# Two PSUM banks for the routed down projection, and the expert's number read ahead of the wait

## The chip, the cores and the metric

One core of one Trainium2 chip runs the whole program. The metric is the device time in microseconds. Its engines work side by side and meet only at semaphores: TensorE (matmuls, with its weight loads on a row of their own), VectorE, ScalarE, GpSimd and SyncE, the last of which only issues transfers here.

## What is computed

A decoder layer on 2048 tokens of width 256: self attention, cross attention to a context, and a mixture of experts with a shared expert. Each adds to the residual. The change lies in the mixture. Cut to that, the reference is:

```python
def _L0_ffn_ref(x, gate_w, expert_up_w, expert_down_w, shared_up_w, shared_down_w):
    xt = x.reshape(-1, H)                       # 2048 x 256
    cw = _combine_weights(xt, gate_w)           # 4 of 16 experts per token, from 2 of 4 groups
    out = jnp.zeros_like(xt)
    for e in range(E):                          # E = 16
        a = _swiglu(xt @ expert_up_w[e].T)      # 256 -> 2 x 176 -> 176
        out = out + cw[:, e:e + 1] * (a @ expert_down_w[e].T)
    out = out + _swiglu(xt @ shared_up_w.T) @ shared_down_w.T
    return out.reshape(Bq, Sq, H)
x = x + _L0_ffn_ref(_layernorm(x, axis=-1), ...)
```

## The kernel before

The tokens go through attention, gate and shared expert in tiles of 128. On the way each token's row (256 values, its number, 16 weights) is scattered into a DRAM tensor `routed`, once for each of its four experts, so that each expert's rows lie together. A table `tabT` is then built: for each of `RT` = 79 tiles of 128 rows, the first row and the expert's number.

The routed stage runs over these 79 tiles, `t` counting them and `k` being `t` modulo `RING` = 8. It is written as a first ring of eight tiles in straight line, a hardware loop over eight rings, and a last ring of seven tiles in straight line. What each engine does for a tile is fixed by its program order:

- SyncE (L384 to L386) loads the rows of tile t + 8 into the ring buffer `xg[k]`, after the sum of tile t has landed (`added`). While it works through the tiles 8 to 23 it also writes a block of padding rows for each of the 16 experts (L391).
- TensorE, in `ring` (L1626 on), for tile t: reads the expert's number of tile t + 1 (`expert`, L1595); turns the rows of tile t + 1 (`rows_in`, two transposes, L1226); down projection of tile t - 1 (`down`, L1613); turns the gated product of tile t (`gated_T`, L1620); up projection of tile t + 1 (`up`, L1604). Each projection is in float32 and shows as four matmuls.
- ScalarE: silu of the gate half (L734), copy of the turned rows (L730), copy of the turned product (L738).
- VectorE: gated product of tile t (`gated`, L1189), then `weighted` for tile t - 1 (L1192 to L1194): it takes the down projection out of PSUM, multiplied by each row's weight for this expert, into `y[k]`, one of eight buffers. The weight's column is found with the expert's number, which VectorE reads from `tabT` into a register (L1193).
- GpSimd (L526, L527) adds `y[k]` to one of two DRAM accumulators, even tiles to one, odd tiles to the other. It waits for `y_done` and for the sum two tiles back to have landed.

The buffers in PSUM are banks: `SB[0]` holds the up projection, `SB[1]` the down projection, `SB[2]` the turned product, `B4` the turned rows. `SB[3]` isn't used in this stage. `down` waits for `aT_ev` (the copy by ScalarE of its operand) and, from the second tile on, for `y_done`: the weighted product of the tile before it, which has to be out of `SB[1]`.

At the end the two accumulators are read back and added to the residual (L1216), and the result is written.

Of the kernel before, what the change touches and what calls it, by code (L numbers as in the profile page):

```python
# [16 lines left out]
ALU = mybir.AluOpType  # L17
# [8 lines left out]
D = 256  # L26
# [6 lines left out]
E, TOPK, GROUPS, TOPG = 16, 4, 4, 2  # L33
# [10 lines left out]
RING = 8  # L44
RT = (TOK * TOPK + E * (P - 1)) // P
RINGS = -(-RT // RING)
LAST = RT - (RINGS - 1) * RING
# [12 lines left out]
def decoder_kernel(nc, x, ctxT, pos, wk, wv, bk, bv, wo, bo, xwq, xwk, xwv, xwout, xbout, gate, upw, downw,  # L60
                   supw, sdownw, identity, identity_b, head_mask, inject_rows, before, rope_freq, region_base, iota_e,
                   token_ids, pad_rows, tile_ids, ones_f, ones_b, out):
    with ExitStack() as ctx:
        def sb(name, shape, dt=F32):
            return ctx.enter_context(nc.sbuf_tensor(name, shape, dt))
# [11 lines left out]
        SB = [scores[:, 512 * k:512 * k + 512] for k in range(4)]  # L77
# [29 lines left out]
        down_s = sb("down_s", [HALF_I, E, 2, D])  # L107
# [93 lines left out]
        tabT = sb("tabT", [1, 2, P], I32)  # L201
# [3 lines left out]
        y = [cosT[:, D * k:D * k + D] for k in range(RING)]  # L205
        probT_flat = probT[:].rearrange("p c q -> p (c q)")
        xg = [(sinT, probT_flat)[k % 2][:, ROW * (k // 2):ROW * (k // 2) + ROW] for k in range(RING)]
# [3 lines left out]
        aT = xn2T[0:HALF_I, :].rearrange("p (c q) -> p c q", c=2)  # L211
# [60 lines left out]
        def first(t):  # L272

            return isinstance(t, int) and t == 0
# [476 lines left out]
        def _(dve):  # L751
# [437 lines left out]
                dve.tensor_tensor(act_, sil, SB[0][:, INTER:2 * INTER], op=ALU.mult).then_inc(S["a_done"], 1)  # L1189

            def weighted(t, k):
                dve.wait_ge(S["dn_done"], t + 1)  # L1192
                e = dve.value_load(tabT[0:1, 1, bass.ds(t, 1)], min_val=0, max_val=E - 1)  # L1193
                dve.tensor_scalar(y[k], SB[1][:, 0:D], xg[k][:, bass.ds(e + (D + 1), 1)], None, ALU.mult).then_inc(S["y_done"], 1)  # L1194

            for k in range(RING):
                gated(k)
                if k:
                    weighted(k - 1, k - 1)
            with dve.Fori(1, RINGS - 1) as g:  # L1200
                for k in range(RING):
                    gated(g * RING + k)
                    weighted(g * RING + k - 1, (k - 1) % RING)
            for k in range(LAST):
                gated(RT - LAST + k)
                weighted(RT - LAST + k - 1, (k - 1) % RING)
# [13 lines left out]
        def _(pe):  # L1220
# [373 lines left out]
            def expert(t):  # L1594
                return pe.value_load(tabT[0:1, 1, bass.ds(t, 1)], min_val=0, max_val=E - 1)  # L1595

            def rows_in(t, k, g):
                pe.wait_ge(S[f"xg_in{k}"], (g + 1) * 16)
                transpose2(B4, xg[k]).then_inc(S["xTp_done"], 1)

            def up(t, e):
                pe.wait_ge(S["xgT_ev"], t + 1)
                for h in range(C2):
                    last = pe.matmul(SB[0][:, 0:2 * INTER], xgT[:, h * P:h * P + P],  # L1604
                                     up_s[:, bass.ds(e, 1), h, :].rearrange("p a n -> p (a n)"), start=h == 0, stop=h == 1)
                last.then_inc(S["up_done"], 1)

            def down(t, e):
                pe.wait_ge(S["aT_ev"], t + 1)
                if not first(t):  # L1610
                    pe.wait_ge(S["y_done"], t)
                for h in range(2):
                    last = pe.matmul(SB[1][:, 0:D], aT[:, h, :], down_s[:, bass.ds(e, 1), h, :].rearrange("p a n -> p (a n)"),  # L1613
                                     start=h == 0, stop=h == 1)
                last.then_inc(S["dn_done"], 1)

            def gated_T(t):
                pe.wait_ge(S["a_done"], t + 1)
                for h in range(2):
                    last = pe.transpose(SB[2][0:HALF_I, h * P:h * P + P], act_[:, h * HALF_I:h * HALF_I + HALF_I], ident[:])  # L1620
                last.then_inc(S["aTp_done"], 1)

            def held_expert(k):
                return pe.snap(e_of[k], min_val=0, max_val=E - 1)

            def ring(g, is_first, is_last):  # L1626


                for k in range(LAST if is_last else RING):
                    t = g * RING + k  # L1630
                    more_tiles = not (is_last and k == LAST - 1)
                    if more_tiles:
                        pe.reg_add(e_of[(k + 1) % 4], expert(t + 1), 0)
                        rows_in(t + 1, (k + 1) % RING, g + (1 if k == RING - 1 else 0))
                    if not (is_first and k == 0):
                        down(t - 1, held_expert((k - 1) % 4))
                    gated_T(t)
                    if more_tiles:
                        up(t + 1, held_expert((k + 1) % 4))
                if is_last:  # L1640
                    down(RT - 1, held_expert((LAST - 1) % 4))

            rows_in(0, 0, 0)
            pe.reg_add(e_of[0], expert(0), 0)
            up(0, held_expert(0))
            ring(0, True, False)
            with pe.Fori(1, RINGS - 1) as g:
                ring(g, False, False)
            ring(RINGS - 1, False, True)


# [62 lines left out]
```

## Time and profile before

| | us |
|---|---|
| median of 3 runs | 611.58 |
| lowest and highest | 610.72, 611.6 |
| the profiled execution | 610.19 |
| its span on the core | 608.4 |
| mean granted clock of TensorE, as a share of 2.4 GHz | 0.972 |

| engine | busy us in the span |
|---|---|
| TensorE, matmuls | 526.4 |
| TensorE, weight loads | 411.2 |
| VectorE | 361.4 |
| GpSimd | 277.9 |
| ScalarE | 261.1 |

The span is one execution from its first to its last record, a little shorter than the time of that execution. Line numbers are those of the kernel before. A row of the timeline gives the start, the duration, and in brackets how long the engine sat idle before it and what ended that. Matmuls are pipelined, and the ends of their records are modelled: the starts are what can be relied on. Rows of a group (x4) are merged. SPq stands for SyncE's issue of a transfer, and DVEq for an instruction of VectorE's sequencer that does no work on data.

### The profile page before, as it was taken

How to read it: one execution, taken by the hardware profiler on the slowest of the kernel's cores; microseconds unless marked ns; L12 is line 12 of the kernel's file. 1: busy time of each engine (PE TensorE's matmuls, PEld its weight loads, DVE VectorE, ACT ScalarE, POOL GpSimd, SP SyncE). 2: the span in 40 equal slices, each digit the busy share in tenths (PEclk: the TensorE clock that was granted, in tenths of full speed). 3: DMA queues.
4: the chain of work that ended last, by engine and by line, in shares of the span. 5: the costliest groups of instructions: out<-in, count | busy, mean ns of one | idle time of the engine just before them, and what ended most of it. 6: DMA issues, size and time to landing. Idle time of an engine off the chain costs nothing. (4 is left out here: it accounts for less than half of the span.)

```text
span 608.4 us, 17843 instructions
## 1 busy us (share of the span) xinstructions
PE 526.4 (87%) x6242; PEld 411.2 (68%) x6243; DVE 361.4 (59%) x1291; ACT 261.1 (43%) x728; POOL 277.9 (46%) x274
## 2 busy tenths in 40 slices
PE   2267989999999999999989758999999999999930
PEld 1146778888888888888867645666766666676720
DVE  4726888888988889888885862323232332323325
ACT  2264445665556655557544403333333333333310
POOL 1422215644456444465344352555556555565640
PEclk9999999999999999999999979999999999999975
DMA  8711211332312322223243124878656656666569
GB/s 258 236 65 34 64 57 48 100 92 73 96 49 96 96 79 90 62 80 101 73 152 107 39 74 87 158 135 157 105 93 104 98 98 98 100 101 98 85 122 335
DMA packets 57013, 63.79 MB, mean 105 GB/s; under 512 B 7793, under 2 KB 51057, under 8 KB 56817
## 3 DMA queue, kind: packets, MB, share of 16 engines
q1 hardware_dynamic: 42208, 42.50, 23.7%
q0 software_dynamic: 14448, 19.31, 19.9%
q8 instruction: 45, 0.74, 0.5%
q10 hardware_dynamic: 288, 1.05, 0.5%
q14 instruction: 24, 0.19, 0.1%
HBM read 34.61 MB, written 28.23 MB: 103 GB/s over the span
## 5 line engine op out<-in xcount | busy, mean ns | idle before, releaser
L1604 PE MATMUL scores<-up_s,xn1T 128*128 x316 | 106.6, 460 | 0.7 <-ACT xn1T L730 0.7
L527 POOL DMA_INDIRECT acc<-cosT,sinT x40 | 62.5, 1563 | 62.9 <-DVE cosT L1194 48.2
L1613 PE MATMUL scores<-down_s,xn2T 88*128 x316 | 88.8, 403 | 2.4 <-DVE cosT L1194 1.8
L527 POOL DMA_INDIRECT acc<-cosT,probT x39 | 60.8, 1558 | 40.5 <-DVE cosT L1194 34.0
L490 POOL TENSOR_TENSOR kT<-kr,ks 128x256 f32<-128x256 f32 x16 | 11.6, 727 | 133.8 <-DVE ks L1092 133.8
L1613 PEld LDWEIGHTS scores<-down_s,xn2T 88*128 88x128 f32 x316 | 53.5, 189 | 21.7 <-issue 15.7
L1604 PEld LDWEIGHTS scores<-up_s,xn1T 128*128 128x128 f32 x316 | 53.7, 190 | 17.6 <-issue 0.9
L738 ACT ACTIVATE xn2T<-scores 88x256 f32<-88x256 f32 x79 | 30.0, 380 | 73.3 <-PE scores L1620 73.3
L1194 DVE TENSOR_SCALAR cosT<-scores,sinT 128x256 f32<-128x256 f32 x40 | 19.3, 484 | 59.3 <-PE scores L1613 56.1
L734 ACT ACTIVATE xn<-scores 128x176 f32<-128x176 f32 x79 | 25.1, 318 | 64.6 <-PE scores L1604 64.6
L1194 DVE TENSOR_SCALAR cosT<-scores,probT 128x256 f32<-128x256 f32 x39 | 18.9, 484 | 56.4 <-PE scores L1613 56.4
L1189 DVE TENSOR_TENSOR xn<-xn,scores 128x176 f32<-128x176 f32 x79 | 26.7, 338 | 39.0 <-ACT xn L734 38.9
L550 ACT ACTIVATE lnv<-mv 128x1 f32<-128x1 f32 x48 | 9.5, 199 | 92.1 <-DVE mv L755 90.8
L1313 PE MATMUL scores<-xn3T_all,sup_s 128*128 128x128 f32 x360 | 44.5, 281 | 2.3 <-POOL xn3T_all L460 2.3
L1313 PEld LDWEIGHTS scores<-xn3T_all,sup_s 128*128 128x128 f32 x360 | 42.8, 196 | 2.5 <-POOL xn3T_all L460 2.4
L477 POOL DMA_INDIRECT routed<-xrow,sloti x32 | 31.4, 982 | 21.2 <-DVE sloti L893 13.8
L477 POOL DMA_INDIRECT routed<-prob,sloti x32 | 31.3, 977 | 20.8 <-DVE sloti L893 12.7
L1085 DVE TENSOR_REDUCE mS<-scores 128x16 f32<-128x1024 f32 x32 | 38.5, 1213 | 0.9 <-PE scores L1276 0.9
L1252 PE MATMUL scores<-qT,kblk 32*128 32x64 f32 x1024 | 32.2, 273 | 0.9 <-DVE mS L1085 0.8
L730 ACT ACTIVATE xn1T<-bank 128x256 f32<-128x256 f32 x79 | 30.4, 385 | 5.9 <-PE bank L1226 5.9
L1350 PE MATMUL bank<-xn2T,xwq_s 128*128 128x128 f32 x256 | 31.6, 277 | 1.4 <-ACT xn2T L631 1.4
L1252 PEld LDWEIGHTS scores<-qT,kblk 32*128 32x128 f32 x1024 | 30.0, 186 | 3.3 <-DVE mS L1085 1.9
(219 smaller groups left out, 1151.5 us busy)
## 6 DMA issues: line engine op xcount, KB each, us to landing
up_s<-in_upw SPq DMA_DIRECT2D x16, 352.0 KB
sinT<-routed SPq DMA_DIRECT2D x40, 136.5 KB, 2.5
probT<-routed SPq DMA_DIRECT2D x39, 136.5 KB, 2.6
acc<-zeros SPq DMA_DIRECT2D x34, 128.0 KB
down_s<-in_downw SPq DMA_DIRECT2D x16, 176.0 KB
routed<-pad SPq DMA_DIRECT2D x17, 136.5 KB, 3.2
xn3T_all<-acc SPq DMA_DIRECT2D x4, 512.0 KB, 6.2
out<-xres SPq DMA_DIRECT2D x4, 512.0 KB, 4.2
```

Of the source, the lines that this page charges most:

```text
L477: pool.indirect_dma_start(routed, bass.IndirectOffsetOnAxis(ap=sloti[t % 2][:, k:k + 1], axis=0), xrow[t % 2], None).then_inc(S[f"scattere ...
L527: pool.indirect_dma_start(acc[k % 2], bass.IndirectOffsetOnAxis(ap=xg[k][:, D:D + 1].bitcast(I32), axis=0), y[k], None, compute_op=ALU.add ...
L730: act.activation(xgT[:], B4[:, 0:D], ACT.Copy).then_inc(S["xgT_ev"], 1)
L738: act.activation(aT.rearrange("p c q -> p (c q)"), SB[2][0:HALF_I, 0:2 * P], ACT.Copy).then_inc(S["aT_ev"], 1)
L1085: dve.reduce_max(mS[:, 2 * h:2 * h + 2, :], scores[:, 1024 * h:1024 * h + 1024] .rearrange("p (r h k) -> p r h k", r=2, k=SEQ), AX.X).then ...
L1189: dve.tensor_tensor(act_, sil, SB[0][:, INTER:2 * INTER], op=ALU.mult).then_inc(S["a_done"], 1)
L1194: dve.tensor_scalar(y[k], SB[1][:, 0:D], xg[k][:, bass.ds(e + (D + 1), 1)], None, ALU.mult).then_inc(S["y_done"], 1)
L1252: last = pe.matmul(SB[r_][:, o:o + SEQ], kblk[g, f, s_, 2 * j:2 * j + 2, :].rearrange("p h k -> p (h k)"), qT[g, f, q], start=f == 0 and j ...
L1313: last = pe.matmul(bank[:, j * P:j * P + P], sup_s[:, h, v, j * P:j * P + P], xn3T_all[:, t, h * P:h * P + P], start=h == 0, stop=h == 1)
L1350: last = pe.matmul(B6[:, o:o + P], xwq_s[:, h, v, f * P:f * P + P], xn2T[:, h * P:h * P + P], start=h == 0, stop=h == 1)
L1604: last = pe.matmul(SB[0][:, 0:2 * INTER], xgT[:, h * P:h * P + P], up_s[:, bass.ds(e, 1), h, :].rearrange("p a n -> p (a n)"), start=h == ...
L1613: last = pe.matmul(SB[1][:, 0:D], aT[:, h, :], down_s[:, bass.ds(e, 1), h, :].rearrange("p a n -> p (a n)"), start=h == 0, stop=h == 1)
```

## The change

Two things change, both in the routed stage.

The down projection of ring position k goes to bank `SB[1 + 2 * (k % 2)]`: even positions to `SB[1]` as before, odd ones to `SB[3]`. `down` gets k as an argument. It now waits for `y_done` to reach t - 1, the weighted product two tiles back, which was the last to read its bank, and the first two tiles don't wait at all. `weighted` reads the bank of its k.

In `weighted`, the read of the expert's number from `tabT` stands ahead of the wait for `dn_done`, where it stood behind it.

```diff
             def weighted(t, k):
+                e = dve.value_load(tabT[0:1, 1, bass.ds(t, 1)], min_val=0, max_val=E - 1)
                 dve.wait_ge(S["dn_done"], t + 1)
-                e = dve.value_load(tabT[0:1, 1, bass.ds(t, 1)], min_val=0, max_val=E - 1)
-                dve.tensor_scalar(y[k], SB[1][:, 0:D], xg[k][:, bass.ds(e + (D + 1), 1)], None, ALU.mult).then_inc(S["y_done"], 1)
+                dve.tensor_scalar(y[k], SB[1 + 2 * (k % 2)][:, 0:D], xg[k][:, bass.ds(e + (D + 1), 1)], None, ALU.mult).then_inc(S["y_done"], 1)
...
-            def down(t, e):
+            def down(t, k, e):
                 pe.wait_ge(S["aT_ev"], t + 1)
-                if not first(t):
-                    pe.wait_ge(S["y_done"], t)
+                if not (isinstance(t, int) and t < 2):
+                    pe.wait_ge(S["y_done"], t - 1)
                 for h in range(2):
-                    last = pe.matmul(SB[1][:, 0:D], aT[:, h, :], down_s[:, bass.ds(e, 1), h, :].rearrange("p a n -> p (a n)"),
+                    last = pe.matmul(SB[1 + 2 * (k % 2)][:, 0:D], aT[:, h, :], down_s[:, bass.ds(e, 1), h, :].rearrange("p a n -> p (a n)"),
                                      start=h == 0, stop=h == 1)
                 last.then_inc(S["dn_done"], 1)
...
                     if not (is_first and k == 0):
-                        down(t - 1, held_expert((k - 1) % 4))
+                        down(t - 1, (k - 1) % RING, held_expert((k - 1) % 4))
...
                 if is_last:
-                    down(RT - 1, held_expert((LAST - 1) % 4))
+                    down(RT - 1, LAST - 1, held_expert((LAST - 1) % 4))
```

On VectorE, in the first ring, one tile's piece of the program stands as follows, with the wait of each instruction beside it. TENSOR_LOAD is the read of the expert's number, ISA are register instructions, TENSOR_TENSOR is the gated product and TENSOR_SCALAR the weighted one.

```order
 L1189 TENSOR_TENSOR xn<-xn,scores 128x176 [waits sil_done]
-L1193 TENSOR_LOAD tabT [waits dn_done]
-L1193 ISA x2
-L1194 ISA
+L1192 TENSOR_LOAD tabT
+L1192 ISA x2
+L1194 ISA [waits dn_done]
 L1194 TENSOR_SCALAR cosT<-scores,probT 128x256
 L1189 TENSOR_TENSOR xn<-xn,scores 128x176 [waits sil_done]
```

The wait for `dn_done` moved from the read of the number to the last register instruction ahead of the weighted product.

On TensorE, in the second tile of the loop's ring, the piece around the down projection (L1613), behind the two transposes of the next rows (L1226):

```order
 L1226 MATMUL bank<-ident,sinT 128x128 [waits xg_in2]
 L1226 MATMUL bank<-ident,sinT 128x128
-L1613 ISA [waits y_done,aT_ev]
+L1611 REGISTER_ALU [waits aT_ev]
+L1613 ISA [waits y_done]
 L1613 MATMUL scores<-down_s,xn2T 128x256
 L1613 ISA
```

One register instruction came in there, as the count to wait for is now computed for this tile apart from t. At the other tiles of the loop the rows are the same, with the lower count in the same wait.

## Rows read from the trace of the kernel before

**Rows 1.** The page, chain of work that ended last, shares of the span by line
```profile
PE scores L1604 15%; PE scores L1613 14%; PE scores L1620 3%; PE bank L1226 3%; DMA prob<-acc 1%; DMA acc<-cosT,sinT 1%; POOL routed L477 0%; SPq L411 0%; DMA routed<-prob,sloti 0%; DMA sinT<-routed 0%; DVEq L1193 0%; DVE cosT L1194 0%; DVE
```

**Rows 2.** Stretches view: us, busy and count of PE, PEld, DVE, ACT, POOL; PEclk, DMA, GB/s
```profile
450.00:500.00 50.00, 49.88 (x222) 34.49 (x221) 15.26 (x38) 18.30 (x56) 28.14 (x19) 1.00 0.63 99
```

**Rows 3.** Timeline of one ordinary tile: start us, us, engine line op out<-in [idle <-releaser]
```profile
456.92 1.35 PE L1604 MATMUL scores<-up_s,xn1T 128*128 x4
...
457.73 0.48 DVE L1194 TENSOR_SCALAR cosT<-scores,probT 128x256 f32<-128x256 f32 x1 [1.36 <-PE scores L1613]
...
458.10 0.38 PE L1226 MATMUL bank<-ident,sinT 128*128 128x128 f32 x2
...
458.45 0.73 PEld L1613 LDWEIGHTS scores<-down_s,xn2T 88*128 88x128 f32 x4 [0.21 <-issue]
458.46 1.12 PE L1613 MATMUL scores<-down_s,xn2T 88*128 x4
...
458.65 0.34 DVE L1189 TENSOR_TENSOR xn<-xn,scores 128x176 f32<-128x176 f32 x1 [0.44 <-ACT xn L734]
458.94 1.56 POOL L527 DMA_INDIRECT acc<-cosT,probT  x1 [1.06 <-DVE cosT L1194]
...
459.42 0.38 PE L1620 MATMUL scores<-ident,xn 128*88 128x128 f32 x2
...
459.64 1.35 PE L1604 MATMUL scores<-up_s,xn1T 128*128 x4
...
460.46 0.48 DVE L1194 TENSOR_SCALAR cosT<-scores,sinT 128x256 f32<-128x256 f32 x1 [1.47 <-PE scores L1613]
```

**Rows 4.** Timeline of the third tile, whose down projection waits for no product
```profile
369.93 1.38 PE L1604 MATMUL scores<-up_s,xn1T 128*128 x4
...
370.85 0.14 PEld L1226 LDWEIGHTS bank<-ident,sinT 128*128 128x128 f32 x1
371.14 0.38 PE L1226 MATMUL bank<-ident,sinT 128*128 128x128 f32 x2
...
371.36 1.03 PE L1613 MATMUL scores<-down_s,xn2T 88*128 x4
...
371.69 0.34 DVE L1189 TENSOR_TENSOR xn<-xn,scores 128x176 f32<-128x176 f32 x1 [2.07 <-ACT xn L734]
...
372.08 0.27 PEld L1620 LDWEIGHTS scores<-ident,xn 128*88 128x88 f32 x2
372.22 0.38 PE L1620 MATMUL scores<-ident,xn 128*88 128x128 f32 x2
...
372.44 0.76 PE L1604 MATMUL scores<-up_s,xn1T 128*128 x2
```

**Rows 5.** The expert's number read on VectorE, whole span: duration ns min/median/max
```profile
L1193 DVEq TENSOR_LOAD <-tabT x79: 300/306/552, 372.4 to 584.4; - x79
```

**Rows 6.** Timeline where the PE loop jumps back: product, then weight load of row transposes
```profile
453.30 0.34 DVE L1189 TENSOR_TENSOR xn<-xn,scores 128x176 f32<-128x176 f32 x1 [0.44 <-ACT xn L734]
...
455.29 0.33 PEld L1226 LDWEIGHTS bank<-ident,probT 128*128 128x128 f32 x2 [0.22 <-issue]
```

**Rows 7.** Timeline of TensorE, first up projection of the stage
```profile
367.38 1.45 PE L1604 MATMUL scores<-up_s,xn1T 128*128 x4 [0.67 <-ACT xn1T L730]
```

**Rows 8.** Timeline of the last tile
```profile
579.16 1.35 PE L1604 MATMUL scores<-up_s,xn1T 128*128 x4
...
585.12 0.48 DVE L1194 TENSOR_SCALAR cosT<-scores,sinT 128x256 f32<-128x256 f32 x1 [2.14 <-PE scores L1613]
```

**Rows 9.** Timeline of GpSimd, a sum that waits for an earlier sum of its parity
```profile
402.25 1.56 POOL L527 DMA_INDIRECT acc<-cosT,sinT  x1 [1.92 <-DMA acc<-cosT,sinT]
```

**Rows 10.** DMA issues from 376 to 402 us: count, median us to landing
```profile
acc<-cosT,sinT POOLq DMA_INDIRECT x5, 4.5
```

**Rows 11.** The same from 430 to 560 us
```profile
sinT<-routed SPq DMA_DIRECT2D x24, 136.5 KB, 2.5
acc<-cosT,sinT POOLq DMA_INDIRECT x25, 3.8
```

## Prediction

> **What bounds the kernel now.** I read the chain of waits first. It is led by TensorE's routed up projection (L1604, 15% of the span) and routed down projection (L1613, 14%) [rows 1], so the routed stage, 79 tiles long, is where the change works. The stretches view then says that TensorE is busy for 49.88 of 50 us there, at a granted clock of 1.00 (2.4 GHz), while its weight loads are busy for 34.49 [rows 2]. Taken at its word, nothing is left to gain. The reader should not stop at that number: a matmul record that starts early and ends late covers a gap.
>
> The timeline of one ordinary tile shows the gap [rows 3]. TensorE's groups start at 456.92 (up), 458.10 (row transposes), 458.46 (down), 459.42 (transposes of the gated product), 459.64 (the next up). The steps are 1.18, 0.36, 0.96 and 0.22, together 2.72 us a tile. The weight load of the down projection carries 0.21 us of idle time. What it waits for stands one row up: VectorE's weighted product of the previous tile runs from 457.73 to 458.21, and the down projection's load starts at 458.45. Both use one PSUM bank. The circle closes: from the down projection (458.46) to its weighted product (460.46) 2.00 us, from a weighted product (457.73) to the next down projection (458.46) 0.73 us, together 2.73 us, which is the period. So the stage is set by this circle, not by the array.
>
> How fast TensorE goes without it, the trace shows too. The very first down projection has no product to wait for. Around it [rows 4] up starts at 369.93, row transposes at 371.14, down at 371.36, the product's transposes at 372.22, up at 372.44: steps of 1.21, 0.22, 0.86 and 0.22. The first is 0.03 long, as its matmul group took 1.38 where the ordinary one took 1.35 [rows 3]; with 1.18 the sum is 2.48 us. I take 2.49, since the times are rounded.
>
> **The change, part by part.** *Two banks.* The down projection now waits for the weighted product two tiles back. That one is over a whole period earlier, so the wait is gone, and with it 0.14 us before the down projection (0.36 to 0.22) and 0.10 us at its first matmul (0.96 to 0.86): 0.24 us a tile, 2.73 to 2.49. What is late next? Two things, both nearly as tight. First the array itself, 2.48. Second the product chain: in the free tile VectorE's gated product ends at 372.03, the load for its transposes starts 0.05 later at 372.08, so it did wait for the product, and they start at 372.22, while the down projection's record still runs (371.36 and 1.03, to 372.39) [rows 4]. The two limits nearly meet, so I expect no second stall, but also next to no reserve.
>
> *The expert's number ahead of the wait.* The read takes 0.31 us (median) on VectorE's queue [rows 5], and between the down projection's recorded end (459.58) and the product's start (460.46) lie 0.88 us [rows 3]. Moving it saves at least 0.31 and at most 0.85 of these (a product that waits for ScalarE alone starts 0.03 after it); I take 0.7, as two register instructions move with it. In the loop this is worth nothing beside the two banks: either part alone breaks the circle (2.73 - 0.7 = 2.03, under 2.49). It is hidden in VectorE's idle time; VectorE works some 0.82 us a tile. It counts only where the last product is on the path, at the end. Queued behind the read on VectorE is the weighted product alone; the next gated product is due over a microsecond behind it.
>
> The Trainium skill's page "DMA: Bandwidth & Descriptors", section "Latency and other measured facts", gives such a register load a floor of some 600 ns. The trace has 306 ns, so the measurement decides; by the page's figure the circle would fall to some 2.1 us, still under the array's period.
>
> *TensorE's loop.* Where the loop jumps back, TensorE's instructions come late. There the gated product ends at 453.64 and the load for the next row transposes starts at 455.29, 1.65 us on [rows 6]. In the free tile that load would be due 0.92 after the up projection's start (370.85 less 369.93), thus at 373.36, only 1.33 us after its product's end (372.03) [rows 4]. So 0.3 us a jump that the bank wait covered until now becomes visible. With the entry there are 8 such places: 2.4 us. Below, this could be nothing (the entry's own step was short); above, 0.4 each. One more register instruction in the loop's second tile lies in the queue's reserve: nothing.
>
> *The sum.* The first up projection starts at 367.38 [rows 7], the last at 579.16 [rows 8]: 211.78 us for 78 periods, 2.715 each. After: 2.55 and 2.51 for the first two (unchanged, they have no wait), 76 x 2.49 = 189.2, and 2.4 for the jumps, 196.7. Saved: 15.1. From the last up projection to the last product there are 5.96 us (579.16 to 585.12). There the read is on the path (0.7), and so is the wait of the last down projection for the product before; together at least 0.95 (0.7 + 0.24) and at most 2.0; I take 1.5. The sums on GpSimd, the last reads and the output behind it only move forward.
>
> Together 16.6 us. The profiled execution took 610.19 us (span 608.40), so 593.6; the median of the runs is 1.39 higher, so **595.0 us**, 2.7% faster.
>
> **Rivals.**
>
> *A. The instruction supply or the product chain takes over (604.9 us).* The limits that meet in one free tile of straight-line code may not meet in the loop, where every tile has more register work before its down and up projections. If the period stopped at 2.62 instead of 2.49, 76 x 0.13 = 9.9 us would stay. For it: no tile of the loop is free of the wait, so its supply is not measured. Against it: in rows 3 the gated product ends at 458.99, and TensorE's transposes start only at 459.42, behind the down projection; they have reserve.
>
> *B. The scattered sums fall behind (599 us).* After each product GpSimd issues a sum into DRAM, 0.73 us after the product's end (458.21 to 458.94) [rows 3]; the sum two tiles later waits until it has landed, and the reload of the tile's row buffer does too. From 376 to 402 us a sum takes 4.5 us to land [rows 10], later 3.8 [rows 11]; early on GpSimd already waits for such landings, 1.92 us in the row shown [rows 9]. Two tiles cost (4.5 + 0.73) = 5.2 us, 2.6 a tile, against 2.49 that TensorE would want. The backlog grows by 0.1 to 0.2 a tile for some 14 tiles, 2 to 3 us. The reserve is the ring of eight buffers: a tile's rows are needed again 7 x 2.49 + 1.2 = 18.6 us after its up projection; product (5.6 by its end), issue 0.73, landing 3.8, SyncE about 1 and the reload 2.5 [rows 11] make 13.6. That leaves 5 us, so TensorE does not feel it in my forecast. Denser traffic at 5.5 us a landing means 3.1 a tile: 14 x 0.62 - 5 = 3.7 us back, near 599. In the late part, (3.8 + 0.73) / 2 = 2.3 a tile, it cannot bind.
>
> *C. The array is full (610.1 us, scarcely faster).* By the busy time of rows 2 the 0.24 us are not there to be had; only the tail's 1.5 us would come. Against it stands the free tile, at 2.48. That this happens is also the case in which the change does nothing of what it says. The Trainium skill, page "Perfetto Trace Analysis", section "Identifying the Most-Contended Engine", holds that the busy share of matmuls tells little of how far TensorE is from its limit, and that the share of weight loads does: by matmuls 610 us, by weight loads (34.49 of 50) room is left. By that rule, the trace agrees.
>
> *D. Slower, by the same sums.* For the reloads to eat the whole 16.6 us, the backlog must reach 21.6 us in 14 tiles, 4.03 us a tile, so a landing of 7.3 us instead of 4.5. From there on the kernel is slower than before; at 8 us by some 5 us, 616. Against it: the demand on the transfers grows by a tenth only (2.73 to 2.49).
>
> **How the numbers follow.** Forecast 0.80, A 0.07, B 0.08, C 0.03, D 0.02. The low end is the forecast without jump costs and with the tail's 2.0: 2.9 less, 592. The high end takes in B and a third of A: 601. Outside lie most of A, C, D, and small misses of my sum, under 0.2. The measurement can tell some 0.2% (1.2 us) from no change. Faster 0.95 (forecast, A, B, and half of C), same 0.03, slower 0.02.
>
> **What would show it.** Right: up projections 2.49 us apart, row transposes to down 0.22, down to the next transposes 0.86, no idle time before the down projection's load; some 0.3 more at each jump; weighted products some 0.2 us after the down projection's recorded end, where it was 0.88. A would show a gap before the product's transposes or before the up projection in every tile; B row transposes that wait for a reload between 390 and 430 us; C a down projection that starts earlier and ends no earlier. A period between 2.55 and 2.62 in the loop would make me wrong in the main term, a loss at jumps over 0.5 us in the second.

## The result, and the profile after

| | before | after |
|---|---|---|
| median of the runs, us | 611.59 | 595.52 |
| lowest and highest | 610.72 to 612.3 | 594.18 to 598.66 |
| the profiled execution | 610.19 | 594.18 |
| its span | 608.4 | 592.3 |
| ratio, with its 95% interval | | 0.9745 (0.9701 to 0.9789) |

The forecast was 595.0 us within 592 to 601. The time fell by 16 us, 2.6%.

The page of the changed kernel: its chain of waits, and the group of the down projection's matmuls (count, busy us, mean ns of one, idle us before).

```profile
PE scores L1604 16%; PE scores L1613 11%; PE bank L1226 3%; PE scores L1620 3%; DMA prob<-acc 1%; DMA acc<-cosT,sinT 1%; SPq L411 1%; POOL routed L477 0%; DMA routed<-prob,sloti 0%; DMA sinT<-routed 0%; POOL acc L527 0%; DVE xres L1216 0%; 
...
L1613 PE MATMUL scores<-down_s,xn2T 88*128 x316 | 82.1, 382 | 0.6 <-ACT xn2T L738 0.6
```

The down projection's share of the chain fell from 14% to 11% [rows 1]; the up projection's, 16% for 15%, hardly changed, on a shorter span. The stretch of 50 us that answers to rows 2 (busy us and count of PE, PEld, DVE, ACT, POOL; PEclk, DMA, GB/s):

```profile
450.00:500.00 50.00, 50.00 (x240) 36.44 (x239) 16.18 (x40) 19.80 (x60) 30.45 (x20) 1.00 0.67 109
```

By matmul busy time TensorE went from 49.88 to 50.00 of 50 us. That would be a gain of a quarter of a percent. The count says more: 240 matmuls against 222 in the same stretch before [rows 2], and the weight loads' busy time rose from 34.49 to 36.44. The clock is the same. So this stage got some 8% faster while the matmul column hardly moved. (A few records can be missing from a trace, so the counts are good to a few per cent.)

The timeline of one ordinary tile and of one behind a jump of TensorE's loop answers to rows 3 and rows 6:

```profile
507.05 1.35 PE L1604 MATMUL scores<-up_s,xn1T 128*128 x4
...
508.24 0.38 PE L1226 MATMUL bank<-ident,sinT 128*128 128x128 f32 x2
...
508.35 0.73 PEld L1613 LDWEIGHTS scores<-down_s,xn2T 88*128 88x128 f32 x4
...
508.45 1.03 PE L1613 MATMUL scores<-down_s,xn2T 88*128 x4
...
508.79 0.34 DVE L1189 TENSOR_TENSOR xn<-xn,scores 128x176 f32<-128x176 f32 x1 [1.15 <-ACT xn L734]
509.18 0.27 PEld L1620 LDWEIGHTS scores<-ident,xn 128*88 128x88 f32 x2
509.32 0.38 PE L1620 MATMUL scores<-ident,xn 128*88 128x128 f32 x2
...
509.54 1.35 PE L1604 MATMUL scores<-up_s,xn1T 128*128 x4
509.64 0.48 DVE L1194 TENSOR_SCALAR cosT<-scores,sinT 128x256 f32<-128x256 f32 x1 [0.52 <-PE scores L1613]
...
510.77 0.20 PEld L1226 LDWEIGHTS bank<-ident,probT 128*128 128x128 f32 x2 [0.45 <-issue]
510.78 0.44 PE L1226 MATMUL bank<-ident,probT 128*128 128x128 f32 x2
...
512.27 1.05 PE L1604 MATMUL scores<-up_s,xn1T 128*128 x3
```

In the ordinary tile the groups start at 507.05 (up), 508.24 (row transposes), 508.45 (down), 509.32 (transposes of the product), 509.54 (up): steps of 1.19, 0.21, 0.87 and 0.22, together 2.49 us. The down projection's load has no idle time in brackets any more, where rows 3 had 0.21. The tile behind the jump takes 2.73 (509.54 to 512.27): its load for the row transposes carries 0.45 us of idle time. The weighted product starts at 509.64, 0.16 us after its down projection's record ended (508.45 and 1.03), where it was 0.88 us.

The first up projection of the stage, for the sum:

```profile
368.47 1.45 PE L1604 MATMUL scores<-up_s,xn1T 128*128 x4 [0.67 <-ACT xn1T L730]
```

And the last tile, which answers to rows 8:

```profile
564.85 1.35 PE L1604 MATMUL scores<-up_s,xn1T 128*128 x4
...
567.34 0.48 DVE L1194 TENSOR_SCALAR cosT<-scores,probT 128x256 f32<-128x256 f32 x1 [0.42 <-PE scores L1613]
567.43 0.38 ACT L738 ACTIVATE xn2T<-scores 88x256 f32<-88x256 f32 x1 [0.88 <-PE scores L1620]
...
567.95 1.13 PE L1613 MATMUL scores<-down_s,xn2T 88*128 x4 [0.56 <-ACT xn2T L738]
...
569.23 0.48 DVE L1194 TENSOR_SCALAR cosT<-scores,sinT 128x256 f32<-128x256 f32 x1 [1.40 <-PE scores L1613]
```

From the last up projection to the last weighted product there are 4.38 us (564.85 to 569.23), where there were 5.96. The last down projection now waits for ScalarE's copy of its operand (567.43 and 0.38, to 567.81), no more for VectorE's product, as it did in the kernel before:

```profile
583.23 1.13 PE L1613 MATMUL scores<-down_s,xn2T 88*128 x4 [1.28 <-DVE cosT L1194]
```

The account of the two profiled executions, by the starts of the first and last up projection, the last weighted product and the end of the span:

| us | before | after | less | forecast |
|---|---|---|---|---|
| to the first up projection | 367.38 | 368.47 | -1.09 | 0 |
| 78 periods | 211.78 | 196.38 | 15.40 | 15.1 |
| to the last weighted product | 5.96 | 4.38 | 1.58 | 1.5 |
| to the end of the span | 23.3 | 23.1 | 0.2 | 0 |

The program ahead of the stage is untouched, and in the profiles of all versions below it took between 366.7 and 371.6 us. So versions are compared below by the length of the 78 periods first, and by their times second. Where no interval is given, the version ran once.

### The profile page after: what moved, and what is told of

It is laid out like the page before. It is cut to its first block and busy times, and to the rows that moved or that the text cites. A ratio compares the mean times of both kernels' runs of the same rounds, so it can differ in the third digit from the quotient of the medians.

```text
span 592.3 us, 17842 instructions
## 1 busy us (share of the span) xinstructions
PE 513.5 (87%) x6242; PEld 409.9 (69%) x6243; DVE 360.9 (61%) x1291; ACT 261.7 (44%) x728; POOL 277.8 (47%) x274
## 5 line engine op out<-in xcount | busy, mean ns | idle before, releaser
L1613 PE MATMUL scores<-down_s,xn2T 88*128 x316 | 82.1, 382 | 0.6 <-ACT xn2T L738 0.6
L1613 PEld LDWEIGHTS scores<-down_s,xn2T 88*128 88x128 f32 x316 | 53.7, 190 | 6.1 <-issue 1.0
```

The source lines that it names most:

```text
L1613: last = pe.matmul(SB[1 + 2 * (k % 2)][:, 0:D], aT[:, h, :], down_s[:, bass.ds(e, 1), h, :].rearrange("p a n -> p (a n)"), start=h == 0, s ...
```

## The parts, alone and together

**Both parts again**, beside its two parts and the version with TensorE's loop written out.

> The change as it is, both parts, beside its parts on the same chip. Both theories: some 595 to 596 us, up projections 2.49 us apart, the last product 4.4 us after the start of the last up projection.

Measured: 596.8 us (595.15 to 598.18), ratio 0.9749 (0.9723 to 0.9776). The 78 periods took 197.14 us.

**Only the banks.** Against the changed kernel:

```diff
             def weighted(t, k):
-                e = dve.value_load(tabT[0:1, 1, bass.ds(t, 1)], min_val=0, max_val=E - 1)
                 dve.wait_ge(S["dn_done"], t + 1)
+                e = dve.value_load(tabT[0:1, 1, bass.ds(t, 1)], min_val=0, max_val=E - 1)
```

> Two banks, the expert's number read behind the wait as before. Theory of the circle (down projection, read, product, next down projection through one bank): the banks alone break it, so the period is 2.49 us as with both, and only the last product comes 0.7 us later: 0.7 us above the change. Rival, the two parts add up (each is worth a share of the 16 us): the period stays between 2.5 and 2.6 us, 600 us or more.

Measured: 598.1 us, ratio 0.9762 (0.9736 to 0.9788). The median period is 2.49 us, the 78 periods took 196.47 us, and the last product comes 5.00 us after the start of the last up projection, 0.62 more than with both parts.

**Only the early read.** Against the kernel before:

```diff
             def weighted(t, k):
+                e = dve.value_load(tabT[0:1, 1, bass.ds(t, 1)], min_val=0, max_val=E - 1)
                 dve.wait_ge(S["dn_done"], t + 1)
-                e = dve.value_load(tabT[0:1, 1, bass.ds(t, 1)], min_val=0, max_val=E - 1)
```

> One bank, the expert's number read ahead of the wait. Theory of the circle: it shrinks from 2.73 to some 2.03 us, below TensorE's own 2.49, so the period is 2.49 us here too; the end waits a little more for the bank, 595 to 597 us. Rival, the bank is what counts: the period stays over 2.6 us and the time over 605 us.

Measured: 595.89 us, ratio 0.9738 (0.9712 to 0.9764). The median period is 2.49 us, the 78 periods took 196.48 us, the last product 4.50 us. Moving one line gives the whole gain, as far as the runs can tell. The two parts do not add up: each breaks the circle by itself. The theory of the circle held in both, and its rivals (a period of 2.5 to 2.6 with the banks alone, over 2.6 with the read alone) fell.

**Two banks, the old wait.** Against the version with only the banks:

```diff
-                if not (isinstance(t, int) and t < 2):
-                    pe.wait_ge(S["y_done"], t - 1)
+                if not first(t):
+                    pe.wait_ge(S["y_done"], t)
```

> Two banks in turn, but the down projection still waits for the product of the tile just before, and the read stays behind the wait: the banks without what they are for. Theory that the wait makes the circle and the bank itself costs or gives nothing: 2.73 us a tile, 611 to 612 us, as before. Rival, matmul and product getting in each other's way in one bank is part of the 2.73 us: faster by some us.

Measured: 613.79 us, where the kernel before took 612.91 beside it; a median period of 2.73 us and 211.70 us for the 78. Matmul and product in separate banks give nothing by themselves. It is the wait that costs.

## The read, doubled

A second read that nothing uses, behind the wait, in the kernel before and in the changed one:

```diff
                 dve.wait_ge(S["dn_done"], t + 1)
+                dve.value_load(tabT[0:1, 0, bass.ds(t, 1)], min_val=0, max_val=PAD_TILE)
```

> The kernel before, with a second read into a register behind VectorE's wait for the down projection, whose value is not used: the read's cost doubled where it lies in the circle. Theory of the circle: the second read takes what the first does (0.6 to 0.75 us with its register instructions), and the whole of it comes into every period, 2.73 becomes some 3.4 us, 50 us more in all, some 660 us. Rival, VectorE has idle time and the stage is set by TensorE's array: nothing changes.

Measured: 667.84 us against 611.4, 56.4 more. The median period is 3.44 us: one more read costs 0.71 us, the estimate for the one that was moved was 0.7. Three rows of its timeline show the circle, a weighted product, the next down projection, the next product:

```profile
500.36 0.48 DVE L1195 TENSOR_SCALAR cosT<-scores,sinT 128x256 f32<-128x256 f32 x1 [2.73 <-issue]
...
501.09 1.13 PE L1614 MATMUL scores<-down_s,xn2T 88*128 x4 [0.70 <-DVE cosT L1195]
...
503.80 0.48 DVE L1195 TENSOR_SCALAR cosT<-scores,probT 128x256 f32<-128x256 f32 x1 [2.71 <-issue]
```

The down projection starts 0.73 us after the product (501.09 less 500.36), as in rows 3, and the next product 2.71 us after that, where it was 2.00.

> The changed kernel with the same second read behind the wait (the first stays ahead of it). Theory: with two banks the down projection has about two periods for its product, so the period stays 2.49 us and only the last product comes 0.7 us later. Rival, the gain of the change hangs on VectorE being early: the period grows here too, by up to 0.7 us a tile.

Measured: 597.31 us, a median period of 2.49 us, 197.37 us for the 78, the last product at 5.12. The same 0.71 us a tile that cost 56 us there cost 0.7 here, at the end; the 78 periods are 0.2 to 1.0 us over the two profiles of the change. The single tile that took longest was 3.28 us, the first behind a jump.

The price of a read depends on where the tile stands in the program. The first and the last ring are straight code. There the period before was 2.63 us and not 2.73, since from the down projection to its product it was 1.90 us and not 2.00, and the doubled read made it 3.25: a read is worth 0.62 us there and 0.71 in the loop. The 0.62 us that the early read saved behind the last tile fits that, as this tile is straight code too.

## What sets the period now

The prediction held two limits for nearly level, the array and the chain through silu and product. Two versions pull them apart.

**The gated product in two halves**, a longer chain with the same work:

```diff
-                dve.tensor_tensor(act_, sil, SB[0][:, INTER:2 * INTER], op=ALU.mult).then_inc(S["a_done"], 1)
+                dve.tensor_tensor(act_[:, 0:HALF_I], sil[:, 0:HALF_I], SB[0][:, INTER:INTER + HALF_I], op=ALU.mult)
+                dve.tensor_tensor(act_[:, HALF_I:INTER], sil[:, HALF_I:INTER], SB[0][:, INTER + HALF_I:2 * INTER], op=ALU.mult).then_inc(S["a_done"], 1)
```

> The changed kernel with VectorE's gated product cut into two instructions of half the width, the same work and some 0.15 to 0.25 us more in the chain up projection, silu, product, transposes, next up projection. Theory that this chain and the array are both at 2.49 us: every added tenth comes into the period at once, 2.65 to 2.75 us, 12 to 20 us more. Rival, the array alone sets the period and the chain has reserve: 2.49 us still.

Measured: 595.72 us, a median period of 2.49 us, 196.94 us for the 78. The timeline of one tile:

```profile
500.02 1.35 PE L1605 MATMUL scores<-up_s,xn1T 128*128 x4
...
501.76 0.24 DVE L1189 TENSOR_TENSOR xn<-xn,scores 128x88 f32<-128x88 f32 x1 [1.15 <-ACT xn L734]
501.92 0.24 DVE L1190 TENSOR_TENSOR xn<-xn,scores 128x88 f32<-128x88 f32 x1
502.21 0.21 PEld L1621 LDWEIGHTS scores<-ident,xn 128*88 128x88 f32 x2 [0.16 <-DVE xn L1190]
...
502.51 1.35 PE L1605 MATMUL scores<-up_s,xn1T 128*128 x4
```

The two halves end 0.40 us after the first began (501.76 to 502.16); the whole product takes 0.34, and with the 0.15 to 0.25 us more that were expected it would have been 0.5 to 0.6. So only 0.06 us went into the chain, and the period took none of it. The expected size of the addition was wrong, and the run alone does not tell how much reserve there is. The addition does show at the jumps: the tiles behind them took 0.06 longer than with the change (2.79 for 2.73, 2.84 for 2.78).

**The down projection on 192 of 256 columns**, less work for the array; the rest of its columns is left out:

```diff
-                    last = pe.matmul(SB[1 + 2 * (k % 2)][:, 0:D], aT[:, h, :], down_s[:, bass.ds(e, 1), h, :].rearrange("p a n -> p (a n)"),
+                    last = pe.matmul(SB[1 + 2 * (k % 2)][:, 0:192], aT[:, h, :], down_s[:, bass.ds(e, 1), h, 0:192].rearrange("p a n -> p (a n)"),
```

> The changed kernel with the down projection on 192 of its 256 columns; a quarter of it is left out, so the result misses these. The array's work shrinks by a quarter of 0.86 us, 0.21 us a tile. Theory that chain and array are both at 2.49 us: the period stays at 2.45 to 2.49 us, since the chain of silu and product still takes that. Rival, the array alone sets it: the period falls to 2.28 us, 16 us less.

Measured: 588.6 us, a median period of 2.425 us, 191.56 us for the 78. Two periods of its timeline:

```profile
501.25 0.82 PE L1613 MATMUL scores<-down_s,xn2T 88*128 x4
...
501.58 0.34 DVE L1189 TENSOR_TENSOR xn<-xn,scores 128x176 f32<-128x176 f32 x1 [1.08 <-ACT xn L734]
501.97 0.17 PEld L1620 LDWEIGHTS scores<-ident,xn 128*88 128x88 f32 x2 [0.20 <-DVE xn L1189]
501.98 0.42 PE L1620 MATMUL scores<-ident,xn 128*88 128x128 f32 x2
...
502.23 1.39 PE L1604 MATMUL scores<-up_s,xn1T 128*128 x4
...
504.66 1.09 PE L1604 MATMUL scores<-up_s,xn1T 128*128 x3
```

The load for the product's transposes starts at 501.97, 0.05 after the product's end (501.58 and 0.34), with idle time ahead of it; from 450 to 550 us TensorE waits for the product in 37 of 41 tiles. So the chain alone takes 2.43 us; that the array alone would have taken 2.28 is the estimate made ahead of the run. Both theories missed: the period fell to neither value, and stopped at the chain's own length, which had been put at 2.45 to 2.49. With the full down projection the array is the bound, at 2.49 us, and the chain has 0.06 us of reserve, which the split product's 0.06 us just used up. That is why it cost nothing.

## The long tiles

The seven tiles behind a jump took 2.83, 2.75, 2.73, 2.78, 2.74, 2.73 and 2.78 us in the profile after, 1.9 us over 2.49 in all. In TensorE's queue the records of the jump there take some 0.44 us, of which the branch itself is 0.21, and the read of the next expert's number, another 0.30, follows them directly.

**TensorE's loop written out**, the other engines' kept:

```diff
-            with pe.Fori(1, RINGS - 1) as g:
+            for g in range(1, RINGS - 1):
                 ring(g, False, False)
```

> The change, with TensorE's eight rings written out in straight line instead of a hardware loop; the other engines keep theirs. Theory that the jumps cost: the seven long tiles of the changed kernel (2.73 to 2.83 us against 2.49) become 2.49 us, together 1.9 us less, 593.6 us. Rival, the long tiles come from the other engines' loops (VectorE, ScalarE, GpSimd jump at nearly the same place) or from fetching more instructions: no gain, or a loss.

Measured: 594.46 us, ratio 0.9708 (0.9684 to 0.9733), where both parts in the same set had 0.9749. The 78 periods took 195.48 us. The tiles behind a jump no longer stand out, so the jumps of the other engines cost TensorE nothing. One single tile took 2.75 us, at 405.7, where TensorE's read of the expert's number took 0.81 us. Besides, there is a tile of 2.56 or 2.57 us every seven or eight tiles. TensorE's queue has 35 instructions a tile in the trace, and from one such tile to the next it is 245 or 280, 255.5 on the average. The 0.07 us lie between the first and the second matmul of the up projection, 0.37 us apart there and 0.30 elsewhere, and no wait is recorded. That points at the count of instructions and not at the rings; the cause stays open.

The repeat of the change (196.38 in one profile, 197.14 in the other) had further long tiles between 387 and 425 us, of 2.55 to 2.69. There TensorE's own read of the next expert's number was slow, 0.48 to 0.82 us. The row of its queue (PEldq; count, then min/median/max in ns) from 417 to 426 us:

```profile
L1595 PEldq TENSOR_LOAD <-tabT x3: 318/687/816, 418.7 to 423.9; - x3
```

and from 470 to 560 us:

```profile
L1595 PEldq TENSOR_LOAD <-tabT x36: 297/302/312, 469.9 to 557.5; - x36
```

Some 0.3 us became up to 0.8, while the 16 DMA engines were busy for 80% of the time; in the later stretch it was 66%. That read stands ahead of the row transposes, and now that the wait for the bank is gone, nothing covers it.

**TensorE's read moved** behind the down projection, where its queue stands idle until the product comes; once with the loop written out, once with the loop:

```diff
                     if more_tiles:
-                        pe.reg_add(e_of[(k + 1) % 4], expert(t + 1), 0)
                         rows_in(t + 1, (k + 1) % RING, g + (1 if k == RING - 1 else 0))
                     if not (is_first and k == 0):
                         down(t - 1, (k - 1) % RING, held_expert((k - 1) % 4))
+                    if more_tiles:
+                        pe.reg_add(e_of[(k + 1) % 4], expert(t + 1), 0)
                     gated_T(t)
```

> The change, with TensorE's rings written out, and TensorE's own read of the next expert's number moved from ahead of the row transposes to behind the down projection, where its queue stands idle for 0.9 us in each tile before the gated product. Theory: the extra length of single tiles that is left with straight code (0.07 to 0.26 us each, 1.2 us in all) comes from that read and from late instructions, which the idle time can take: stage 194.5 to 195 us against 196.4 to 197.1 of the change, and 1 us under the version with straight code alone. Rival: the read then ends behind the gated product and delays its transposes, so that the period grows over 2.49 us in every tile.

Measured: 593.82 us, ratio 0.9691 (0.9663 to 0.9720). The 78 periods took 195.22 us. The tiles of 2.56 or 2.57 stayed, 255.5 instructions apart as before; all others but the first two are at 2.49 or 2.50. Against straight code alone that is 0.26 us less, the one tile of 2.75, where 1 us was expected, and 194.5 to 195 was just missed: those tiles do not come from the read.

> The change with TensorE's read moved in the same way, its hardware loop kept. Theory: where the loop jumps, the jump's 0.39 us no longer stand ahead of the row transposes (reserve there 0.7 us more) but part of them reaches the product's transposes (reserve 0.2 us), so the jumps cost 0.1 to 0.2 us instead of 0.25, and slow reads while traffic is dense cost nothing: 0.5 to 1.5 us less than the change. Rival: in the loop each tile has more register instructions and the read delays the product's transposes in every tile, 4 us or more.

Measured: 593.64 us, ratio 0.9693 (0.9662 to 0.9725). The tiles at the jumps are 0.02 and 0.07 over 2.49 at the first two and at 2.49 at the other five; expected was 0.1 to 0.2 at each. The 78 periods took 195.87 us, of which one single tile holds 1.25: it waited for its rows.

```profile
428.18 0.34 SPq L386 DMA_DIRECT2D sinT<-routed  x1
...
429.18 1.35 PE L1604 MATMUL scores<-up_s,xn1T 128*128 x4
...
431.21 0.20 PEld L1226 LDWEIGHTS bank<-ident,sinT 128*128 128x128 f32 x2 [1.25 <-DMA sinT<-routed]
```

TensorE's load for the row transposes waits until 431.21. The reload that SyncE issued at 428.18 had only then landed, 3.0 us later. It was issued late itself, as the sums of this profile started up to 4.8 us after their products. Without this one wait the stage would take 194.6 us; as measured, the version written out, at 195.22, is shorter. The median with the loop is 3.2 us below that of the change, in another set of runs; the ratios to the kernel before (0.9693 and 0.9749) have intervals that touch, so the gain is likely and not shown.

Moved, the read itself was not short: from 460 to 560 us it took 0.51 us in the median with the loop and 0.54 written out, up to 0.67, where it had been 0.30, with the DMA engines busy for 67%. So dense traffic is not all that lengthens a read; what else does is not shown. Behind the down projection it cost TensorE nothing.

## The reserve of the ring of buffers

**The reload of a row buffer waits for the sum two tiles later too**, so that rows arrive later by that much:

```diff
-                sp.wait_ge(S[f"added{k % 2}"], g * 16 * (RING // 2) - 16 * (RING // 2 - 1 - k // 2))
+                sp.wait_ge(S[f"added{k % 2}"], g * 16 * (RING // 2) - 16 * (RING // 2 - 2 - k // 2))
```

> The changed kernel, where SyncE reloads a row buffer only after the sum two tiles later has landed, so that the reserve of the ring of eight shrinks by two periods, 5 us. Theory that the change leaves 4 to 5 us of reserve, and 3 us between 400 and 430 us where the sums land late: TensorE waits for rows there for some 2 us in all and hardly later, 597 to 600 us. Rival, reserve is large anyway: no difference. Rival, the reserve was nearly gone: over 605 us.

Measured: 604.44 us; 203.09 us for the 78 periods, 6 to 7 over the change. From 385 to 570 us TensorE's load for the row transposes waited so (us in all, times, longest):

```profile
PEld bank L1226 <- DMA sinT<-routed: 9.0, 16, 2.2
...
PEld bank L1226 <- DMA probT<-routed: 5.7, 15, 1.0
```

Rows were late 31 times, all along the stage, and the longest tile took 4.46 us. Neither expectation fits: the reserve is there, but smaller than the 4 to 5 us that were worked out for the late part, since there too tiles waited: 21 times from 440 to 570 us, up to 1.0 us each.

In the changed kernel GpSimd waits more for landings of earlier sums. From 450 to 560 us, in its profiled execution:

```profile
POOL acc L527 <- DVE cosT L1194: 17.3, 18, 1.2
POOL acc L527 <- DMA acc<-cosT,sinT: 15.2, 10, 1.8
```

and a sum's time to landing from 376 to 402 us, which answers to rows 10:

```profile
acc<-cosT,sinT POOLq DMA_INDIRECT x6, 4.3
```

Landing took 4.3 us against 4.5, so denser work did not slow single sums. But in this execution GpSimd waited nearly as long for landings as for products, in the late part too. How long differs from one execution to the next: in the same stretch the repeat of the same kernel waited 6.7 us for such landings and 27.4 for products, the kernel before 3.1 and 38.3. The sums start up to 2.4 us after their product, in the repeat up to 2.7; before it was mostly 0.73 and at most 1.8.

## Why the prediction was right, and where a step missed

- **The circle sets the stage.** Shown from four sides: either part breaks it, the banks without their looser wait don't, and a doubled read enters the period in full (3.44 us).
- **2.49 us without it.** Read from a single tile, 0.24 less in two steps. Measured 2.49, steps 0.21 and 0.87.
- **Either part alone would do.** As forecast, 196.47 and 196.48 us for the 78 periods.
- **The read is worth 0.7.** Measured 0.71 us a tile in the loop's circle, 0.62 in straight code and at the end.
- **"The two limits nearly meet".** Right in kind: 2.43 and 2.49, so 0.06 us of reserve. The further word, "next to no reserve", is the size that the runs put a number to; it was enough.
- **The jumps, 2.4 us.** Over-sized: 0.3 at eight places was forecast, and it was 0.27 at seven, the entry cost 0.01. The reason, that TensorE's instructions come late there, held in part: written out, the long tiles are gone, but with the loop kept and only the read moved they are nearly gone too. It took the jump and the read in a row.
- **The tail, 1.5 us.** 1.58, of which the banks alone gave 0.96 (5.96 to 5.00) and the early read on top 0.62. Both causes named were there; the value was picked between bounds of 0.95 and 2.0, so that it came this close is in part luck.
- **Rival A** fell: the period in the loop is 2.49 as in straight code. Something that the loop adds was there, 0.10 us a tile, but in VectorE's part of the circle (2.00 for 1.90 us), and it went with the circle; that it is the register work is likely and not shown.
- **Rival B** was taken for out of reach in the late part ("it cannot bind"). That sentence failed in its letter: GpSimd waits for landings there, 10 times for 15.2 us in one execution and 5 times for 6.7 in the other. The reserve of 5 us that kept TensorE clear of it was over-sized: with 5 us less, TensorE should hardly have waited late, and it waited from start to end. In the version with the loop and the moved read a reload came too late without that. In the changed kernel's own two profiles no tile waited for a reload, so the miss did not reach the forecast.
- **Rival C** (the array is full) fell with the result. The statement of the Trainium skill, page "Perfetto Trace Analysis", section "Identifying the Most-Contended Engine", that matmul busy time is no measure of what is left, agrees with the trace: 49.88 of 50 us before, 50.00 after, and 8% more tiles in the same time. The share of the weight loads pointed the right way (34.49 of 50) and not at the amount: after the change it is 36.44 of 50, and the array already sets the period.
- **What the prediction left out** is that TensorE's own reads take up to 0.8 us while transfers are dense. It costs about 1 us in the repeat and nearly nothing in the first profile; how much of the spread of the runs (594.18 to 598.66) it makes is not shown.

The 1.39 us that the median lay over the profiled execution before were carried over as they were; after, the difference is 1.34. With four runs spread over 4.5 us, and a repeat at 596.8, a median within 0.5 us of the forecast is in part luck.

## What to carry to other kernels

Look for a wait whose length hides in matmul records: add up the starts of the groups over one period, and walk the waits until they close to a circle. If the circle's length is the period, what is cut from it pays in full until the next limit is reached, and beyond that nothing, so the cheapest cut may do; here it was one line that moves a register read ahead of a wait. The first tiles, which have nothing to wait for yet, showed here what the period would be after.

## What was not expected of the hardware

- A read of one number into a register took 0.30 us on TensorE's queue from 470 to 560 us, and up to 0.82 us between 417 and 426 us, with the DMA engines busy for 66% and 80%. Behind the down projection it took 0.51 to 0.54 us in the median at 67%. On VectorE it made 0.71 us in all with its register instructions in the loop, and 0.62 in straight code.
- A gated product cut in two took 0.40 us where the whole took 0.34. The second half starts 0.16 us after the first and overlaps it.
- A jump of TensorE's loop cost 0.24 to 0.34 us while a read followed it directly, and 0.07 at the most, at five of seven nothing, once that read stood behind the down projection.
- With TensorE's program written out, one matmul in some 256 of its instructions (255.5 on the average) started 0.07 us late, without a recorded wait.
